# A new order of work in the last phase, two probability buffers, and gated-expert tiles in loops of four

### What does this kernel compute?

```python
def _L0_ffn_ref(x, router_w, w_gate, w_up, w_down, sw_gate, sw_up, sw_down):
    ...
    h = jax.nn.silu(g) * u            # two of seven experts for each token
    ...
def _L3_xattn_ref(x, mem_padding_mask, keys, values, Wq, bq):
    queries = jnp.einsum('bqd,ed->bqe', x, Wq) + bq
    att = jnp.einsum('bqd,bkd->bqk', queries, keys) / sqrt_d
    att = att + jnp.swapaxes(mem_padding_mask, 1, 2)
    att_softmax = jax.nn.softmax(att, axis=2)
    return jnp.einsum('bqk,bkd->bqd', att_softmax, values)
def _L3_ffn_ref(hidden_states, W1, b1, W2, b2, Wg1, bg1, Wg2, bg2, expert_scales, expert_biases):
    routing_scores = jax.nn.relu(flat @ W1 + b1) @ W2 + b2
    gate = jax.nn.sigmoid(jnp.tanh(flat @ Wg1 + bg1) @ Wg2 + bg2)
    ...
    top_idx = jnp.argmax(expert_probs, axis=-1)
    routed = flat * expert_scales[top_idx] + expert_biases[top_idx]
x = x + _L3_xattn_ref(_layernorm(x, axis=-1), mask_BxS2x1_fk0, ctx_1024, ctx_1024, L3_xattn_Wq, L3_xattn_bq)
x = x + _L3_ffn_ref(_layernorm(x, axis=-1), ...)
```

### Which lines change?

In the last phase the order of the pieces within a step is new on TensorE, ScalarE and VectorE, the probabilities have two buffers, and the mask product is a piece of its own, apart from the scores. In the gated-expert run the loops of TensorE and VectorE hold four tiles instead of two, and TensorE reads the expert's number between the two gate-and-up halves instead of right before the down projection.

```diff
--- before.py
+++ after.py
@@ -1174,7 +1174,7 @@
     xhat_e = res.norm_rows[:, 0, :, :, 0:D]
     xhat_d = ph.sb("xhat", [P, TB, D])
     ctxT, ctx, mask = ph.sb("ctxT", [P, 2, BLK]), ph.sb("ctx", [P, 2, TB, D]), ph.sb("mask", [2, 2, BLK])
-    xT, qT, prob, probT = ph.sb("xT", [P, BLK]), ph.sb("qT", [P, BLK]), ph.sb("prob", [P, TB, P]), ph.sb("probT", [P, BLK])
+    xT, qT, prob, probT = ph.sb("xT", [P, BLK]), ph.sb("qT", [P, BLK]), ph.sb("prob", [P, 2, TB, P]), ph.sb("probT", [P, BLK])
     nmax, total, inv, q_bias = ph.sb("nmax", [P, TB]), ph.sb("total", [P, TB]), ph.sb("inv", [P, 2, TB]), ph.sb("q_bias", [P, 1])
     eT, hT, glog, thg, sgate = (ph.sb(n, shape) for n, shape in (
         ("eT", [P, BLK]), ("hT", [P, BLK]), ("glog", [P, TB]), ("thg", [P, TB]), ("sgate", [P, TB])))
@@ -1249,21 +1249,23 @@
                 after(pe, h_done, i - 3)
                 pe.matmul(bank_q[:, :], res.w_q3[:, :], xT[:, :], start=True, stop=True).then_inc(q_ps, 1)
 
-            def scores(i, p, half):
+            def offsets(i, p, half):
                 pe.wait_ge(ctxT_in[p], 32 * (half + 1))
                 after(pe, exp_done, i)
                 pe.matmul(bank_s[:, :], res.batch_rows[:, :], mask[:, p, :], start=True, stop=True)
+
+            def scores(i, p):
                 pe.wait_ge(q_done, i + 1)
                 for t in range(TB):
                     op = pe.matmul(bank_s[:, bass.ts(t, P)], qT[:, bass.ts(t, P)], ctxT[:, p, bass.ts(t, P)],
                                    start=False, stop=True, skip_group_check=True)
                 op.then_inc(score_ps, 1)
 
-            def turn_prob(i):
+            def turn_prob(i, p):
                 pe.wait_ge(exp_done, i + 1)
                 after(pe, pick_done, i - 2)
                 for t in range(TB):
-                    op = pe.transpose(bank_p[:, bass.ts(t, P)], prob[:, t, :], res.ident[:, :])
+                    op = pe.transpose(bank_p[:, bass.ts(t, P)], prob[:, p, t, :], res.ident[:, :])
                 op.then_inc(probT_ps, 1)
 
             def attend(i, p, half):
@@ -1310,24 +1312,26 @@
                 op.then_inc(expert_ps, 1)
 
             def step(s, q, h):
+                if 1 <= s <= NB:
+                    turn_prob(s - 1, (q + 1) % 2)
+                if 4 <= s:
+                    expert(s - 4)
                 if 0 <= s + 1 < NB:
                     queries(s + 1)
                 if 1 <= s <= NB:
-                    turn_prob(s - 1)
-                if 4 <= s:
-                    expert(s - 4)
-                if 1 <= s <= NB:
                     attend(s - 1, (q + 1) % 2, h * 2 + (q - 1) // 2)
-                if 0 <= s + 1 < NB:
-                    scores(s + 1, (q + 1) % 2, h * 2 + (q + 1) // 2)
                 if 2 <= s < NB + 2:
                     turn_back(s - 2, (q + 2) % 4)
                 if 0 <= s + 2 < NB:
                     turn_front(s + 2)
+                if 0 <= s + 1 < NB:
+                    offsets(s + 1, (q + 1) % 2, h * 2 + (q + 1) // 2)
                 if 2 <= s < NB + 2:
                     hidden(s - 2)
                 if 3 <= s < NB + 3:
                     pick(s - 3)
+                if 0 <= s + 1 < NB:
+                    scores(s + 1, (q + 1) % 2)
                 if 2 <= s < NB + 2:
                     route(s - 2)
 
@@ -1336,12 +1340,12 @@
 
         @block.scalar
         def _(act):
-            def exponentials(i):
+            def exponentials(i, p):
                 act.wait_ge(nmax_done, i + 1)
-                after(act, probT_ps, i)
+                after(act, probT_ps, i - 1)
                 after(act, inv_done, i)
                 for t in range(TB):
-                    op = act.activation(prob[:, t, :], bank_s[:, bass.ts(t, P)], ACT.Exp, bias=nmax[:, t:t + 1], accum_out=total[:, t:t + 1])
+                    op = act.activation(prob[:, p, t, :], bank_s[:, bass.ts(t, P)], ACT.Exp, bias=nmax[:, t:t + 1], accum_out=total[:, t:t + 1])
                 op.then_inc(exp_done, 1)
 
             def gate(i):
@@ -1381,18 +1385,18 @@
                 act.activation(pickT[:, :], bank_p[0:E3, :], ACT.Copy).then_inc(pick_done, 1)
 
             def step(s, q, h):
-                if 0 <= s < NB:
-                    exponentials(s)
+                if 2 <= s < NB + 2:
+                    ln.normalise(act, s, s - 2, TB, xhat_e[:, (q + 2) % 4, :, :], scaled_done, s - 5)
                 if 3 <= s < NB + 3:
                     gate(s - 3)
+                if 1 <= s <= NB:
+                    turned_prob(s - 1)
+                if 0 <= s + 2 < NB:
+                    ln.normalise(act, s, s + 2, 0, xhat_d, xT_ps, s + 2)
+                if 0 <= s < NB:
+                    exponentials(s, q % 2)
                 if 0 <= s + 1 < NB:
                     query(s + 1)
-                if 1 <= s <= NB:
-                    turned_prob(s - 1)
-                if 2 <= s < NB + 2:
-                    ln.normalise(act, s, s - 2, TB, xhat_e[:, (q + 2) % 4, :, :], scaled_done, s - 5)
-                if 0 <= s + 2 < NB:
-                    ln.normalise(act, s, s + 2, 0, xhat_d, xT_ps, s + 2)
                 if 2 <= s < NB + 2:
                     turned_back(s - 2)
                 if 0 <= s + 2 < NB:
@@ -1501,37 +1505,37 @@
 
             def step(s, q, h):
                 attending, routing, joining = 0 <= s < NB, 3 <= s < NB + 3, 4 <= s
+                if s + 3 < NB:
+                    add_returned(s + 3, (q + 3) % 4, h + (q + 3) // 4)
+                if routing:
+                    score(s - 3)
                 if attending:
                     maximum(s)
                 if routing:
-                    score(s - 3)
-                if s + 3 < NB:
-                    add_returned(s + 3, (q + 3) % 4, h + (q + 3) // 4)
-                if attending:
-                    inverses(s, q % 2)
-                if routing:
                     gate(s - 3)
+                    tops(s - 3)
                 if joining:
                     rescale(s - 4, q)
                 if routing:
-                    tops(s - 3)
+                    indices(s - 3)
                 if 1 <= s <= NB:
                     residual(s - 1, (q + 1) % 2)
                 if routing:
-                    indices(s - 3)
+                    first_index(s - 3)
                 if s + 3 < NB:
                     dve.wait_ge(returned.added, s + 4)
                 if 1 <= s <= NB:
                     dve.wait_ge(x_done, s)
                 ln.statistics(dve, s)
                 if routing:
-                    first_index(s - 3)
+                    choose(s - 3)
                 ln.aggregate(dve, s)
-                if routing:
-                    choose(s - 3)
                 ln.variance(dve, s)
                 if joining:
                     add_bias(s - 4)
+                if attending:
+                    inverses(s, q % 2)
+                if joining:
                     finish(s - 4, q % 2, h * 2 + q // 2 - 2)
 
             dve.tensor_scalar(q_bias[:, :], res.cols[:, 9:10], scale, None, ALU.mult).then_inc(ready, 1)
@@ -2233,8 +2237,8 @@
         def _(pe):
             expert_of = [pe.alloc_register(f"i_expert{p}") for p in range(2)]
 
-            def turn(j, p, h):
-                pe.wait_ge(rows_in[p], 16 * (h + 1))
+            def turn(j, p, half):
+                pe.wait_ge(rows_in[p], 16 * (half + 1))
                 after(pe, lo_done, j)
                 for a in range(SUB):
                     op = pe.transpose(bank_t[:, bass.ts(a, P)], rows[:, p, a, 0:D], res.ident[:, :])
@@ -2253,8 +2257,10 @@
                                            start=(term == 0), stop=(term == 2))
                 op.then_inc(gu_ps, 1)
 
+            def read_expert(j, p):
+                pe.reg_load(expert_of[p], routed.tile_expert[0:1, bass.ds(j, 1)])
+
             def down_proj(j, p):
-                pe.reg_load(expert_of[p], routed.tile_expert[0:1, bass.ds(j, 1)])
                 e = pe.snap(expert_of[p], min_val=0, max_val=7)
                 pe.wait_ge(hid_done, 2 * j + 2)
                 after(pe, result_done, j - 1)
@@ -2264,16 +2270,20 @@
                                        down[:, bass.ds(e, 1), c, :].rearrange("p a d -> p (a d)"), start=(c == 0), stop=(c == CH - 1))
                 op.then_inc(y_ps, 1)
 
-            def step(j, p, h):
+            def step(j, q, h):
+                p = q % 2
                 gate_up(j, p, 0)
+                if behind(j, 1):
+                    read_expert(j - 1, 1 - p)
                 gate_up(j, p, 1)
                 if not isinstance(j, int) or j + 1 < n:
-                    turn(j + 1, 1 - p, h + p)
+                    turn(j + 1, 1 - p, h * 2 + (q + 1) // 2)
                 if behind(j, 1):
                     down_proj(j - 1, 1 - p)
 
             turn(0, 0, 0)
-            run_pairs(pe, step, n)
+            run_ring(pe, step, n, 4)
+            read_expert(n - 1, 1)
             down_proj(n - 1, 1)
 
         @block.scalar
@@ -2344,7 +2355,7 @@
```

(2 more changed lines are left out.)

### What does the profiler show before the change?

One profiled execution on the slowest core, in us unless ns is written; L12 is line 12 of the kernel. 1 busy time (PEld: TensorE's weight loads), 2 busy tenths in 40 slices (PEclk: granted clock), 3 DMA queues, 4 the chain that ended last, 5 costly groups with the idle time before them and its releaser, 6 DMA issues. The chain is left out here.

```text
span 1856.0 us, 36693 instructions
## 1 busy us (share of the span) xinstructions
PE 1425.4 (77%) x9246; PEld 1168.5 (63%) x9247; DVE 1237.2 (67%) x4353; ACT 853.7 (46%) x2159; POOL 779.9 (42%) x896
## 2 busy tenths in 40 slices
PE   4999978998899999995965556478542886578886
PEld 3888857776899999993642333367432665355554
DVE  3888877776455555547977888778775554446655
ACT  2777733332344444331327888645222232446553
POOL 1222136766244444441129999511465566111110
PEclk9999989999899999997985666589555999668785
DMA  6111001113211111113410000022211222212210
GB/s 227 41 40 40 17 17 43 43 42 82 75 51 53 51 53 51 50 47 114 127 34 1 1 0 0 6 89 87 102 36 58 70 74 61 81 57 75 69 58 29
DMA packets 95265, 104.40 MB, mean 56 GB/s; under 512 B 12756, under 2 KB 70758, under 8 KB 94280
## 3 DMA queue, kind: packets, MB, share of 16 engines
q1 hardware_dynamic: 78512, 67.66, 12.6%
q0 software_dynamic: 12928, 26.67, 4.1%
q10 hardware_dynamic: 3736, 9.07, 1.4%
HBM read 69.73 MB, written 33.62 MB: 56 GB/s over the span
## 5 line engine op out<-in xcount | busy, mean ns | idle before, releaser
L2201 POOL DMA_INDIRECT routed_back<-i_result,i_dest x140 | 136.3, 974 | 216.0 <-ACT i_result L2298 192.6
L2333 DVE TENSOR_TENSOR norm_rows<-norm_rows,i_bank_u 128x512 f32<-128x512 f32 x140 | 96.3, 688 | 159.7 <-ACT norm_rows L2289 159.7
L1684 POOL DMA_INDIRECT routed_rows_in<-norm_rows,f_row_slot x128 | 127.2, 993 | 66.8 <-issue 66.8
L2263 PE MATMUL i_bank_y<-down_sb,norm_rows 128*128 x1120 | 140.0, 279 | 2.1 <-issue 0.7
L2263 PEld LDWEIGHTS i_bank_y<-down_sb,norm_rows 128*128 128x128 f32 x1120 | 130.3, 192 | 9.9 <-issue 9.4
L2289 ACT ACTIVATE norm_rows<-i_bank_g 128x512 f32<-128x512 f32 x140 | 83.7, 598 | 113.7 <-PE i_bank_u L2252 113.7
L1149 POOL TENSOR_TENSOR d_ln_rstd<-d_ln_var,minus_half 128x8 f32<-128x8 f32 (+1 forms) x20 | 28.3, 1416 | 219.6 <-DVE d_ln_var L1141 208.0
L2252 PE MATMUL i_bank_g<-i_x_hi,i_mine 128*128 128x256 f32 x560 | 113.8, 296 | 2.5 <-DVE i_x_lo L2321 2.5
L2252 PE MATMUL i_bank_u<-i_x_hi,i_mine 128*128 128x256 f32 x560 | 107.7, 285 | 0.0
L1933 ACT ACTIVATE f_silu<-f_bank_g 128x512 f32<-128x512 f32 x64 | 38.2, 597 | 125.3 <-PE f_bank_u L1870 120.1
L2328 DVE CAST i_mine<-f_parts 128x2048 fp32r x70 | 85.7, 1225 | 9.3 <-PEq L1828 9.1
(11 more groups left out here) (414 smaller groups left out, 4548.4 us busy)
## 6 DMA issues: line engine op xcount, KB each, us to landing
i_rows<-routed_rows_in SPq DMA_DIRECT2D x70, 130.0 KB
b_returned_y<-routed_back SPq DMA_DIRECT2D x32, 256.0 KB, 3.5
j_rows<-routed_rows_in SPq DMA_DIRECT2D x72, 64.5 KB
x_sb<-in_x SPq DMA_DIRECT2D x16, 256.0 KB, 2.7
a_ctxT<-in_ctxT SPq DMA_DIRECT2D x16, 256.0 KB, 2.7
b_ctxT<-in_ctxT SPq DMA_DIRECT2D x16, 256.0 KB
c_ctxT<-in_ctxT SPq DMA_DIRECT2D x16, 256.0 KB, 2.7
c_ctx<-in_ctx SPq DMA_DIRECT2D x16, 256.0 KB, 2.8
```

The lines of the kernel that those rows point to most:

```text
L1684: pool.indirect_dma_start(out=self.r.rows_in, out_offset=bass.IndirectOffsetOnAxis(ap=index, axis=0), in_=rows[:, c, p, t, :], in_offset=N ...
L2201: pool.indirect_dma_start(out=routed.back, out_offset=bass.IndirectOffsetOnAxis(ap=dest[:, q, a, 0:1], axis=0), in_=result[:, q % 2, a, :] ...
L2263: op = pe.matmul(bank_y[p][:, bass.ts(a, D)], hid[:, p, c // 2, c % 2, bass.ts(a, P)], down[:, bass.ds(e, 1), c, :].rearrange("p a d -> p ...
L2333: dve.tensor_tensor(hid[:, p, k, :, :], silu[:, k, :, :], bank_u[k][:, :].rearrange("p (a n) -> p a n", a=2), ALU.mult)\
```

### What were the times without the change?

| | |
|---|---|
| time, median of 3 | 1858.67 us (1856.76 to 1860.1) |
| profiled execution, time | 1857.85 us |
| its span | 1856.0 us |
| TensorE busy | 1425.4 us, 77% |
| VectorE busy | 1237.2 us, 67% |
| ScalarE busy | 853.7 us, 46% |
| granted TensorE clock, mean | 0.841 |

### Faster or slower?

The edit saved 3.0% of the run time.

The changed kernel took 1803.99 us (median of 4 runs, 1802.32 to 1806.35), the kernel before, beside it, 1859.38 us: a ratio of 0.9703, with a 95% interval of 0.9685 to 0.9721, so about 55 us less. The profiled execution took 1803.51 us, with a span of 1801.7 us.

The account below looks back on a forecast made before the run. It took TensorE to bound the last phase, by its own work and two waits in each step. 1858.7 us less 32 for the waits and 6 for the gated-expert loops gave about 1820 us, range 1792 to 1842.

Parts of the forecast that it names:

- 32 us from the waits in the last phase: Last phase: TensorE's two waits, 2.66 us a step, 43 us over sixteen steps; three quarters, 32 us, come back.
- The hidden activation runs under the picks and the scores: Last phase: picks and scores stand between hidden and route, hiding TensorE's 1.0 us wait for the hidden activation each step.
- The copy of the probabilities runs under the expert and query products: Last phase: these products stand between turning the probabilities and attending, hiding TensorE's 1.66 us wait for the copy each step.
- a ring over the normalisation, VectorE and GpSimd: Last phase: a 1.66 us normalisation precedes the probability copy, its statistics hang on the previous attend; nearly a step long.
- With two buffers the exponentials no longer hang on the turn: Last phase: with two probability buffers the exponentials need not wait for the turn and leave the way to the copy.
- 5 to 10 us, I take 6, from the gated-expert loops: Gated-expert run: loops of four and the earlier register read remove half to all of 35 gaps of 0.3 us.
- The longer tile: Gated-expert run: tiles alternately take 4.95 and 5.25 us; the longer has 0.33 us of issue ahead of its down projection.
- The way to a slower kernel: Last phase: two normalisations lose 3.3 us a step against 2.66 won; 1864 us in all; chance of slower 0.06.

### Why was the prediction right, and where it was wrong?

The forecast was 1820 us, in a range of 1792 to 1842; measured were 1804.0 us. The direction held, the range held the time, and the gain was 55 us where 38 had been summed. That the time came so near is in part luck: one term was too large and another was missing.

**Main cause of the outcome.** The new order of the pieces in the last phase takes away idle time of TensorE, and its granted clock rises, so that the same matmuls run faster. Between the first attend (the product of the turned probabilities with the context) and the last, here called the steady part, 42.7 us were gained: 19.1 us are less idle time (41.25 to 22.19 us), 23.6 us are shorter matmuls (177.35 to 153.71 us of busy time, clock 0.74 to 0.81). A second execution of each order gave 17.6 us and 31.0 us, with clocks of 0.72 and 0.85. The other parts of the change don't explain it: one probability buffer instead of two left the time as it was, and the moved register read shortened only the gated-expert run. How much the new order on TensorE, on ScalarE and on VectorE brought each was not taken apart.

That the clock hangs on what TensorE does in its waits was shown apart from the order: with matmuls of no use put into TensorE's two waits of each step, in the old order, the clock of that stretch was 0.98, the kernel's own matmuls took 129.9 us, and the kernel 1823.3 us instead of 1857.4. The same added work put where TensorE does not wait left the waits in place; the clock was 0.81 and the kernel took 1869.1 us against 1862.0. That it is the shorter idle time that lifted the clock in the new order is likely but not shown: the sum of the idle time does not order the traces. It was 24.4 us at a clock of 0.98 with the waits filled, and 22.2 us at 0.81 in the changed kernel.

**"32 us from the waits in the last phase": the step that was mis-sized.** It was 2.66 us of waits in each of 16 steps, three quarters of it to come back, and the clock was left as something that "widens the range downwards". Idle time gave 19 us, not 32, and the clock, which had no term, gave 24. The two errors partly cancelled. The profile before held the hint: a clock of 0.80 in this phase beside 1.00 where TensorE never waits. A term for it could have been worked out from rows, since matmuls of one shape stood there at 1.10 and at 2.08 us for two:

```profile
1721.83 1.10 PE L1250 MATMUL d_bank_q<-d_xT,w_q_sb 128*128 128x512 f32 x2
...
1733.80 2.08 PE L1287 MATMUL d_bank_q<-d_eT,w_h_sb 128*128 128x512 f32 x2
```

**"The hidden activation runs under the picks and the scores."** Right: that wait fell from 14.1 to 1.6 us in the steady part.

**"The copy of the probabilities runs under the expert and query products."** Half right. That wait fell from 27.5 to 15.6 us. The reason given for the rest, a ring over the normalisation, VectorE and GpSimd that became nearly as long as the step, named the wrong ring. It was the transfer of the returned rows: issued behind the output's store at the end of a step, and wanted by VectorE's first piece of the next, since the new order moved this addition from third to first. VectorE waited 29.9 us there, against 1.5 us before. With the transfer issued before the store, and nothing else changed, the kernel took 1778.8 us, 25 us less than with the change as it was, and a step took 10.6 us instead of 11.7; so the ring that was forecast is no longer than 10.6 us.

**"With two buffers the exponentials no longer hang on the turn."** Wrong as a cause of gain. With one buffer in the new order the kernel took 1799.6 us, within the intervals the same as with two. By the code it is ScalarE's order, copy first and exponentials afterwards, that freed the copy; no run changed that order alone.

**"5 to 10 us, I take 6, from the gated-expert loops."** Right in size: 7.8 us. The forecast put it down to two causes together. With the register read moved alone, and loops of two tiles, the run from first to last down projection took 342.4 us, against 342.7 with both and 350.5 before. The read is enough for all of it; loops of four with the read left where it was were not run. The longer tile, read off one pair as 5.25 us, mostly took 5.1 to 5.2 us.

**The way to a slower kernel**, two normalisations of 1.66 us delaying the copy and the exponentials in each step, did not come about as a loss: TensorE's wait for the exponentials ahead of the mask product came to 3.0 us in all. Not forecast, and small: the phase's first steps, up to the first attend, became 4.1 us shorter, and its end 1.6 us.

What stays open: what in the new order lifts the clock, and why, of two steps with the same waits, one runs at the higher clock and the next at the lower. And the stages between the gated experts and the last phase, which no kernel here changed, took 754.8 to 760.4 us in the eight traces, so single spans are good to some 5 us only.

### What carries over to other kernels?

Where TensorE waits often and its granted clock is below full, price a removed wait twice: once as the wait, and once as the matmuls around it, which may run faster; filling the waits with matmuls of no use is a cheap way to measure the second part, and took 34 us off this kernel with the old order. Put them where the engine waits: elsewhere they made it 7 us slower. After a reordering ask, for each piece that now comes first on its engine, when its input is issued and behind what: here one transfer queued behind a store that waits for the step's last result cost 25 us. In a loop that keeps its engine full, try a register read well ahead of the instructions that use it: here this took 8 us off a run of 70 tiles.

### What did the runs show of the hardware?

- Added work made the kernel faster. 25.1 us of useless matmuls (16.7 + 8.4) in the steady part, placed in waits, lifted the clock from 0.74 to 0.98 and took 47.5 us off the others (177.35 to 129.9 us).
- The same kind of work away from the waits took 33.4 us and gave 26.5 us back (177.35 to 150.9 us), at a clock of 0.81. So it is not the waits' length in us alone that sets the clock: they were 42.0 us with the work added (27.6 + 14.4) and 41.6 us before (27.5 + 14.1), over a part of 226.1 instead of 218.6 us. Nor is it the sum of all idle time: 24.4 us at 0.98 with the waits filled, 22.2 us at 0.81 in the new order, 13.9 us at 0.87 with the returned rows fetched early.
- A register read in TensorE's own stream, right before the down projection, showed as about 0.3 us of idle issue in most of the second tiles of a two-tile loop (30 gaps, 8.7 us). Moved ahead by half of the gate and up products it cost nothing that the trace shows: 69 steps from down projection to down projection in 342.4 us, 4.96 us each, where before it was 350.5 us, 5.08 us each.
